# The second half of x fetched through ScalarE's own DMA queue

### What does this kernel compute?

```python
xn = _layernorm(x, axis=-1)
q, k, v = split(xn @ Wq), split(xn @ Wk), split(xn @ Wv)            # 16 heads of 16
q_amp, k_amp = _amp_norm(q), _amp_norm(k)                           # softplus, then divided by its RMS
q_phi, k_phi = pi * tanh(split(xn @ Wqp)), pi * tanh(split(xn @ Wkp))
scores = scale * q.k + lam * scale * (q_amp cos(q_phi) . k_amp cos(k_phi) + q_amp sin(q_phi) . k_amp sin(k_phi))
attn = softmax(where(causal, scores, -inf)) @ v
out = x + attn @ Wo + (silu(xn @ wg.T) * (xn @ wu.T)) @ wd.T        # wg, wu, wd = int32 / 127
```

### Which lines change?

The second half of x is no longer issued by SyncE as its second transfer. ScalarE issues it as its first instruction, in front of the table load. The transfer has the same source, destination, size and semaphore.

```diff
         @block.sync
         def _(sp):
             half = NT // 2
-            for n in range(2):
-                sp.dma_start(x_in[:, n * half:(n + 1) * half],
-                             x[n * half * P:(n + 1) * half * P].rearrange("(t p) d -> p t d", p=P)).then_inc(x_loaded[n], 16)
+            sp.dma_start(x_in[:, 0:half], x[0:half * P].rearrange("(t p) d -> p t d", p=P)).then_inc(x_loaded[0], 16)
...
         @block.scalar
         def _(act):
+
+            act.dma_start(x_in[:, NT // 2:], x[NT // 2 * P:].rearrange("(t p) d -> p t d", p=P)).then_inc(x_loaded[1], 16)
             act.preload_act_table_set(EXP_SET)
```

### Where does the old version spend its time?

One profiled execution on the slowest core, in us unless ns is written; L12 is line 12 of the kernel. 1 busy time (PEld: TensorE's weight loads), 2 busy tenths in 40 slices (PEclk: granted clock), 3 DMA queues, 4 the chain that ended last, 5 costly groups with the idle time before them and its releaser, 6 DMA issues.

```text
span 113.3 us, 1902 instructions; the slowest of 8 cores (109.5 to 113.3 us)
## 1 busy us (share of the span) xinstructions
PE 97.6 (86%) x721; PEld 48.9 (43%) x721; DVE 64.8 (57%) x105; ACT 64.7 (57%) x89; POOL 33.4 (29%) x31
## 2 busy tenths in 40 slices
PE   6972896568888899999998999999899999999850
PEld 4641331214673234343342543434344575646630
DVE  2476616874989983199789975856653003102360
ACT  4017249999999322466879793945277508734200
POOL 6950002500019566937604614940000000000000
PEclk9999769999999558999999999999999999999997
DMA  2989987107000009999300002693000000000014
GB/s 55 214 268 289 312 266 240 22 0 185 6 0 0 3 0 230 121 208 213 71 0 0 0 7 49 184 259 73 0 0 0 0 1 6 0 0 6 0 53 144
DMA packets 5955, 9.87 MB, mean 87 GB/s; under 512 B 680, under 2 KB 3256, under 8 KB 5944
## 3 DMA queue, kind: packets, MB, share of 16 engines
q1 hardware_dynamic: 5944, 9.72, 34.9%
HBM read 4.46 MB, written 0.52 MB: 44 GB/s over the span
## 4 chain that ended last, share of the span: by engine, by line
PE 61%; DVE 13%; ACT 11%; DMA 6%; issue 4%; SPq 1%; DVEq 0%
PE ps_w L779 9%; PE ps_ot L957 8%; PE ps_m L933 8%; PE ps_w L845 6%; DMA probs<-in_Wk 6%; PE ps_ot L845 5%; PE ps_m L941 5%; PE ps_m L790 4%; PE ps_w L768 4%; DVE row_max L640 3%; PE ps_w L772 2%; DVE row_max L642 2%; PE ps_m L893 2%; PE ps_w L790 2%; PE ps_w L893 2%
## 5 line engine op out<-in xcount | busy, mean ns | idle before, releaser
L508 ACT ACTIVATE probs<-ps_m 128x1024 f32<-128x1024 f32 x20 | 20.3, 1022 | 8.1 <-PE ps_m L941 7.8
L640 DVE TENSOR_REDUCE row_max<-ps_m 128x2 f32<-128x1024 f32 (+2 forms) x14 | 12.2, 909 | 3.3 <-PE ps_m L790 3.3
L768 PE MATMUL ps_w<-x_hi,w_f 128*128 128x512 f16 x32 | 9.3, 418 | 4.1 <-DVE x_lo L583 2.5
L933 PE MATMUL ps_m<-stacks 128*128 128x512 f16 (+3 forms) x64 | 12.1, 301 | 0.5 <-DVE row_max L642 0.4
L957 PE MATMUL ps_ot<-probs,v_sb 128*17 128x512 f32 (+3 forms) x128 | 10.4, 436 | 0.0
L640 DVE TENSOR_REDUCE row_max<-ps_w 128x2 f32<-128x768 f32 (+2 forms) x10 | 7.6, 794 | 4.8 <-PE ps_w L790 4.6
L293 POOL TENSOR_TENSOR h_lo<-feat_w,h_hi 128x512 f16<-128x512 f32 x6 | 6.9, 1156 | 7.8 <-DVE h_hi L630 4.9
L941 PE MATMUL ps_m<-strips 17*128 17x512 f16 (+3 forms) x64 | 7.8, 301 | 0.0
L800 PE MATMUL ps_ot<-still 128*128 128x256 bf16 x36 | 6.6, 363 | 1.1 <-POOL still L345 1.1
L933 PEld LDWEIGHTS ps_m<-stacks 128*128 128x128 f16 x64 | 5.3, 98 | 4.9 <-issue 1.9
L670 DVE RECIPROCAL recip<-ps_ot 128x16 f32<-128x16 f32 x4 | 1.0, 255 | 11.2 <-PE ps_ot L966 11.2
(11 more groups left out here) (134 smaller groups left out, 202.1 us busy)
## 6 DMA issues: line engine op xcount, KB each, us to landing
stacks<-cs_part SPq DMA_DIRECT2D x12, 256.0 KB, 3.9
stacks<-dot_part SPq DMA_DIRECT2D x4, 256.0 KB, 4.7
probs<-in_w_gate SPq DMA_DIRECT2D x1, 768.0 KB, 9.3
probs<-in_w_up SPq DMA_DIRECT2D x1, 768.0 KB, 11.3
probs<-in_w_down SPq DMA_DIRECT2D x1, 768.0 KB, 13.3
x_in<-in_x SPq DMA_DIRECT2D x2, 256.0 KB, 3.5
strips<-dot_part SPq DMA_DIRECT2D x4, 128.0 KB, 4.3
out<-x_in SPq DMA_DIRECT2D x2, 256.0 KB, 3.0
```

The costliest lines, as they stand in the source:

```text
L508: act.activation(probs[:, q, f], m_banks(s), ACT.Exp, scale=SCORE).then_inc(exp_done, 1)
L640: ins = dve.tensor_reduce(row_max[:, j, q, qt, f % 2::2], m_banks(s)[:, :, c0:c1], AX_X, ALU.max)
L768: ins = pe.matmul(ps_w[:, z], w_f[:, n, wx, c, j * P:(j + 1) * P], x_hi[:, c], start=(k == 0), stop=False)
L933: pe.matmul(banks[:, bank, col:col + width], stacks[:, j, h, KEY, kt * P:(kt + 1) * P], stacks[:, j, h, QRY, kt * P:S], start=(n < 2), sto ...
```

### What were the times without the change?

| what | before |
| --- | --- |
| time, median of 3 timed runs | 124.55 us |
| the three runs | 114.32, 124.55, 124.62 us |
| the profiled execution's own time | 115.11 us |
| its span on the slowest core, core 4 | 113.3 us |
| spans of the 8 cores | 109.5 to 113.3 us |
| busy on core 4: TensorE, VectorE, ScalarE, GpSimd | 97.6, 64.8, 64.7, 33.4 us |
| transfer of either half of x, issue to landing | 3.0 and 4.0 us |
| wait of the statistics for x, both halves | 2.0 us |
| ScalarE's wait for Wk | 2.3 us |

### What happened to the run time?

New time over old: 1.0187, so slower.

| what | before | changed |
| --- | --- | --- |
| time, median of the timed runs (10 each) | 116.24 us (114.32 to 124.62) | 117.2 us (116.02 to 118.25) |
| changed / before | | 1.0187, 95% interval 1.0124 to 1.0249 |
| the profiled execution's own time | 115.11 us | 117.34 us |
| spans of cores 0, 2, 4, 6 | 112.9, 110.9, 113.3, 109.5 us | 115.3, 115.6, 112.7, 114.1 us |
| spans of cores 1, 3, 5, 7 | 112.2, 110.6, 110.4, 112.3 us | 108.2, 110.1, 110.6, 108.8 us |

What follows compares the result with a forecast made beforehand. The prediction took the start as bound by transfers, with Wk's landing and not x setting its end; 124.55 us less 0.3 us from Wk's earlier landing gave about 124.3 us, range 113.6 to 125.2 us.

Steps and rivals of the forecast that it cites:

- Wk, and with it the end, 0.3 us earlier: Start of the kernel: Wk lands 0.1 to 0.5 us earlier, likeliest 0.3 us, and most of that survives to the end.
- the bytes ahead of Wk stay the same: Opening transfers: weights issue about 0.5 us sooner behind unchanged bytes, DMA engines already 0.93 busy, so only part is gained.
- about 0.9 us of slack before x_hi: Layer norm on x's second half: it can run about 0.9 us later before x_hi, the split of transposed x, is delayed.
- The stated way to a slower kernel: Start: x's halves share DMA engines, first lands 1.5 us later, end moves about 0.5 us to 125.0; over 2% slower 0.07.
- The later work passes on what it gets: After the start: work waits for VectorE, ScalarE and TensorE in turn, and most of the 0.3 us should survive.
- both levels of the kernel before: Whole-kernel time: runs of before at 114.32, 124.55 and 124.62 us, two levels the change does not touch; range holds both.
- stays within 2%: Whole-kernel time, compared at the same level: chance 0.85 of a change within 2%, faster by over 2% 0.08.
- The table load: ScalarE's start: the load moves from 0.74 to about 1.2 us, ends at about 2.5 us, and costs nothing.

### Why was the prediction wrong?

**The main cause.** The change is 1.9% slower because x arrives late on one core of each pair, and x arrives late there because the weights are issued 0.5 us earlier and run against it. On the slowest core x landed 6.59 us after its issue and the first projection began at 13.89 us, where it was at 11.72 us before. The runs that show it: with the weights held back until x was there, x landed within 4.4 us on every core although it still used both queues; with both queues and Wq issued when it always was, the statistics began by 5.92 us on all of 16 cores (7.36 us in the change); with SyncE alone fetching x in one issue and the weights 0.5 us early, x was late again, up to 8.47 us, and the kernel took 1.032 of the time; with that one issue and Wq at its old time, the mean span of a core fell from 1.8 to 0.2 us above the kernel before. That a late x by itself makes the kernel slower, a run shows in which one queue fetched the second half of x behind Wq: 1.036 of the time (1.0044 to 1.068). How much of the 1.9% the change would get back with its weights on time, no run measured as a ratio. The order of issue did not protect x: on core 2, 532 KB of weights had moved when x's last piece came (106 KB before).

**Wk, and with it the end, 0.3 us earlier.** The forecast held that the bytes ahead of Wk stay the same and that its earlier issue is given back only in part. For Wk this was right on half of the cores: on cores 1, 3, 5 and 7 the split of Wk starts at 7.9 to 8.3 us (8.2 to 8.7 before), and their spans are shorter, 109.4 us in the mean against 111.4 (110.7 on the four cores of the kernel before that compare best, see below). But the time is that of the slowest core, and on cores 0, 2, 4 and 6 the same bytes served the weights at the cost of x. The step that failed is the one before it: that x has about 0.9 us of slack before x_hi, so nothing happens to it. The slack was read on one core, core 4; in the same execution the chains of cores 0, 2 and 6 already began with the second half of x (on core 0 it landed at 6.02 us, 4.78 us after its issue), so on these x had no slack to lose. And in the sum x was taken as unchanged or earlier. On the slowest core the first statistics moved from 3.81 to 7.36 us, and the layer norm became the chain.

**The stated way to a slower kernel.** It named the sharing of the DMA engines and the first half landing as late as the second, and priced it at 1.5 us of delay, 0.5 us at the end. The mechanism was near, the size was not: the first piece of x_lo ended 2.17 us later. The first statistics began 3.55 us later (3.81 to 7.36), since the weights, not only the other half of x, were in the way. And the statistics of all four tiles (1.41 us) now stand behind the landing, where before the last two (0.75 us) did: another 0.66 us.

**The later work passes on what it gets.** The forecast took a shift at the start through to the end nearly one for one, and left TensorE's clock out. A late x also costs clock. On core 2 TensorE now waits 3.05 us between its warm-up and the transposes and 1.25 us between these and the first projection (0.82 and 2.45 us before, on core 4), and is granted 1.2 GHz for 6.8 us from 10.5 us on (before, for 3.4 us from 12.8 us on). With the warm-up lengthened from 14 to 26 pairs of matmuls, x nearly as late, the kernel took 1.0046 of the time before (0.9978 to 1.0114). A least-squares fit over the 74 undisturbed cores of eleven profiled executions gives the same picture: span = 106.0 + 0.48 x (start of the layer norm's first ScalarE step) + 0.37 x (us at 1.2 GHz before 20 us) + 0.12 x (the same from 20 to 35 us) + 0.40 x (from 35 to 60 us), with 0.6 us left over per core. In the changed kernel the even cores start that step 2.2 us later than the odd ones (8.45 against 6.27) and have 6.8 us more at the low clock before 20 us (7.68 against 0.85): 1.0 and 2.5 us of their 5.0 us. That is a fit, not an experiment. Core 2 against core 4 before looks otherwise: core 4's first twelve projection matmuls ran mostly at the low clock too (4.3 us against 4.4), and the lateness of 2.17 us is nearly the whole difference of 2.3 us, but the two cores also differ in how long the clock is low later on (6.8 against 0 us from 20 to 35 us, 3.4 against 6.8 from 35 to 60). What part of the loss is lateness and what part is clock stays open.

**Where the range held.** The measured 117.2 us lies inside the forecast range of 113.6 to 125.2 us because that was made wide enough for both levels of the kernel before, not because the mechanism was seen. That the change stays within 2% came true by little (1.9%) and through luck: the forecast was 0.3 us faster, and the direction was wrong.

**The table load** did move by 0.51 us and cost nothing, as forecast.

**Why one core of a pair.** The two cores of a pair did not run at the same time. By the time stamps of the records, core by core, the first instruction came (us after core 0's):

```
core      0       1       2       3       4       5       6       7
before    0.0  1783.5  3168.9    -0.1     0.3   812.2   284.6     0.0
changed   0.0  5712.1     0.2   865.3     0.3  3143.7    -0.2   329.3
```

All eleven profiled executions look like this: four cores, one of each pair (which one varies from run to run, so the stamps of all eight cores read on one clock), start within 0.8 us of one another, and each of the other four starts at least 60 us away from any core and 97 us away from its partner, when the fetching of x is long over. In the changed kernel the cores that start together are the late ones. Their layer norm's first ScalarE step is at 8.45 us in the mean, where the kernel before has 6.53 us on the cores that start together; on the cores that start apart it is 6.27 against 6.28 us. The spans follow: 114.4 against 112.3 us together, 109.4 against 110.7 us apart. With the weights held back until x was there, that step was at 6.42 us together and 5.85 us apart. So in the change the early weights made x late only where three other cores began to fetch at the same moment: core 2 moved 98 and 229 GB/s in the stretches 2 to 3 and 3 to 4 us, core 3, which ran apart, 236 and 317. What the four share that slows them is not shown, and no run chose when a core starts. That a core is slowed by its partner's weights is ruled out by the stamps, as the partner had none under way. The Trainium skill, "HBM Reference", section "Specifications (TRN2)", says that the two cores of a pair share their memory's bandwidth; no run here can show it, since in none of the profiled executions did both fetch x at once. The Trainium skill, "DMA: Bandwidth & Descriptors", section "Two DMAs through the same engine are not ordered", says that nothing orders transfers across the 16 engines; the 788 KB of weights that overtook x in one queue agree with it.

### What carries over to other kernels?

A free issue slot is not free bandwidth. When the first transfers gate everything, a slot that goes missing lets the bulk behind it start sooner, and it may land on the small transfer that is waited for; if the small one matters, hold the bulk back by a wait, and look at all cores, not only the slowest one of before: the slack that matters is that of the core with the least. Look also at when the cores of one profile started; a core that ran apart from the others does not show what they do to each other. Moving a transfer to a second queue changes when everything left on the first queue starts: test the two effects apart.

### What was not expected of the hardware?

Position in a queue did not order the landings: with 512 KB of x in front, up to 788 KB of weights had moved before x was complete, and x took 7.72 us on one core and 3.8 us on its partner.

With the weights issued half a microsecond earlier, x could come far later: the first statistics of core 2 began at 3.59 us before and at 7.36 us in the change, which also has both halves of x in flight at once. In these runs the two cores of a pair differed by up to 3.9 us, while with the weights at their old time the latest of 24 cores started its statistics at 5.92 us.

In the change x was late only on the cores that started together: of eight cores in one profiled execution four start within 0.8 us of one another and the rest 60 us or more away from any other.

Twelve more pairs of idle matmuls brought the changed kernel from 1.019 to 1.005 of the kernel before; the granted clock was then 1.00 over the first projections of all eight cores.
